# Extra full-size identity products on TensorE in the first attention loop's first steps, ahead of two gate-logit loops and ahead of an output projection

## The chip, the core and the metric

The kernel runs on one core of a Trainium2 chip. The metric is the device time of one execution in microseconds (us). TensorE (PE in the profile) has two clock levels, 1.2 and 2.4 GHz; the profile shows the granted level as a share, 0.50 or 1.00. "PEld" is TensorE's loading of stationary operands, DVE is VectorE, ACT is ScalarE, POOL is GpSimd, SP is SyncE.

## What is computed

32 samples of 93 tokens (16 image patches and 77 text tokens), 192 features each, pass through two blocks:

```python
h = concat(tokenise_image(x), embed_text(x_txt))           # 32 x 93 x 192
h = h + random_feature_attention(layernorm(h))             # 12 heads of 16, 16 features, causal
h = h + moe_top2(layernorm(h))                             # 8 experts, gate logits = xn @ Wg
h = h + quantised_attention(layernorm(h))                  # 8-bit ranges, integer softmax, projection
h = h + moe_switch(layernorm(h))                           # 9 experts, one of them shared by all
```

## The kernel before

The program is a row of stages, each a block in which every engine has its own instruction list, ordered by hand and tied by semaphores; a barrier stands between stages. Most loops go over the 32 samples and are software pipelines: the helper `pipeline` emits in step j the parts of samples j, j-1, j-2 and so on, with the first steps written out and the rest in a hardware loop. The engines run in the order of their lists.

**First attention loop** (`rfm_attention`). For sample m = j-1 TensorE waits for the transposed normalised rows (`s_xnt`) and for VectorE's exponents of the sample before (`s_arg`), and forms the feature projection into the PSUM tile `p_qk` (L462, 96 or 97 rows by 93 columns, 408 columns streamed). VectorE turns `p_qk` into `arg` (L549 to L555) and signals `s_arg`. Around it in the same step stand score products (L436, 32 rows), value products (L454, 32 columns), transposes (L429, L469, L487, L497), value and output projections (L476, L503). An fp32 product shows as two MATMUL rows in the trace, a transpose as one.

**Gate logits** (`normalised_logits`), used twice: ahead of the top-2 experts (stage 1) and ahead of the routed experts (stage 3). SyncE loads the gate (three small transfers on `s_w`); VectorE works out the row scales and then the normalised rows `xn` (L637); TensorE waits for `s_w`, then per sample does two transposes into `p_x` (L615) and two products of 8 or 9 columns with the gate (L622). ScalarE copies `xn` (L595) and the transposed rows (L601), in stage 3 also a second copy of the transposed rows (L600, twice per sample). Both VectorE and TensorE wait for the same `s_w`.

**Output projection** of the quantised attention (`quantised_attention`, its sixth part). VectorE works out a range and splits the weights into three bf16 parts (L1537 to L1550, signal `s_w`); TensorE waits for `s_w`, then per sample does two bf16 transposes (L1517) and six bf16 products of 192 columns (L1526). ScalarE rounds (L1497) and copies (L1503, L1494), VectorE clamps (L1557) and takes ranges (L1561, L1562).

The last loop over routed blocks (L1907 to L1968) is not edited; some of its rows serve as prices. The constant `g.ident` is a 128x128 fp32 identity that is loaded once at the start.

Of the kernel before, what the change touches and what calls it, by code (L numbers as in the profile page):

```python
# [13 lines left out]
F32 = mybir.dt.float32  # L14
# [17 lines left out]
STEPS = 4  # L32
MAGIC = float(1.5 * 2 ** 23)
EPS_Q = 1.1920928955078125e-07
NO_TOKEN = 1000000
QC = 3
QB = H // 4 * QC
# [6 lines left out]
def at(base, k):  # L44

    return base + k
# [16 lines left out]
def wait(eng, sem, value):  # L63

    if not isinstance(value, int) or value > 0:
        eng.wait_ge(sem, value)  # L66


def pipeline(eng, steps, lags, emit, per=STEPS):

    peeled = (lags + 1) // per + 1
    for b in range(0, peeled * per, per):
        for j in range(per):
            emit(b, j, lambda lag, j=b + j: j >= lag)
    with eng.Fori(peeled, steps // per) as i:
        for j in range(per):
            emit(i * per, j, lambda lag: True)
    for j in range(lags):  # L80
        emit(steps, j, lambda lag, j=j: j < lag)


def chain(eng, sem, n, length):
# [204 lines left out]
def rfm_attention(nc, g, a):  # L289
# [8 lines left out]
    with ExitStack() as ctx:  # L298
# [36 lines left out]
        with nc.Block() as block:  # L335
# [85 lines left out]
            @block.tensor  # L421
            def _(te):
                te.wait_ge(s_w, 16 * 5)
                te.wait_ge(g.s_const, 16 * g.CONSTS)

                def feature_transposes(j, b):
                    flat = feat[:, (j - 2) % 2].rearrange("p h f -> p (h f)")
                    for t in range(b * TI, b * TI + TI):
                        last = nc.tensor.transpose(p_ft[:, b, t % TI * L:t % TI * L + L],  # L429
                                                   flat[:, 32 * G * t:32 * G * t + 32 * G], g.ident[0:L, 0:L])  # L430
                    return last

                def score_products(j, tiles):
                    for t in tiles:
                        for q in range(G):
                            last = nc.tensor.matmul(p_a[:, q, t * L:t * L + L],  # L436
                                                    feat_t[32 * q:32 * q + 32, (j - 3) % 2, TI + t],
                                                    feat_t[32 * q:32 * q + 32, (j - 3) % 2, t], start=True, stop=True)
                    return last

                def emit(base, j, has):


                    if has(3):
                        te.wait_ge(s_featt, at(base, j - 2))
                        wait(te, s_mask, at(base, j - 3))
                        score_products(j, range(0, TI // 2))
                    if has(4):
                        te.wait_ge(s_mask, at(base, j - 3))
                        te.wait_ge(s_vx, at(base, j - 3))  # L450
                        wait(te, s_hadd, at(base, j - 4))
                        for h in range(H):
                            t, q = h // 4, h % 4
                            last = nc.tensor.matmul(p_vt[32 * q:32 * q + 32, t * L:t * L + L], vx[:, (j - 4) % 4, h],  # L454
                                                    am[:, (j - 4) % 2, h // G, h % G], start=True, stop=True)
                        last.then_inc(s_vt, 1)
                    if has(1):
                        m = at(base, j - 1)
                        te.wait_ge(s_xnt, m + 1)
                        wait(te, s_arg, m)  # L460
                        for t in range(2):
                            last = nc.tensor.matmul(p_qk[0:L, 0:NQK], xn_t[0:KH + t, (j - 1) % 2, t], w_feat[0:KH + t, t],  # L462
                                                    start=t == 0, stop=t == 1)
                        last.then_inc(s_proj, 1)
                    if has(4):
                        m = at(base, j - 4)
                        te.wait_ge(s_avc, m + 1)
                        for t in range(H // 4):
                            last = nc.tensor.transpose(p_av[:, t * 128:t * 128 + 128], av[:, t], g.ident[:])  # L469
                        last.then_inc(s_av, 1)  # L470
                    if has(3):
                        score_products(j, range(TI // 2, TI)).then_inc(s_a, 1)
                    if has(1):
                        te.wait_ge(s_xnt, at(base, j))
                        for t in range(2):
                            last = nc.tensor.matmul(p_xv[0:L, 0:D], xn_t[0:KH + t, (j - 1) % 2, t], w_v[0:KH + t, t],  # L476
                                                    start=t == 0, stop=t == 1)
                        last.then_inc(s_v, 1)
                    if has(2):
                        te.wait_ge(s_feat, at(base, j - 1) * 2)  # L480
                        wait(te, s_featt, at(base, j - 2))
                        feature_transposes(j, 0)
                    if has(4):
                        te.wait_ge(s_norm, at(base, j - 3))
                        flat = att[:, (j - 4) % 2].rearrange("p h d -> p (h d)")
                        for t in range(2):
                            last = nc.tensor.transpose(p_at[:, t * L:t * L + L], flat[:, t * KH:t * KH + KH],  # L487
                                                       g.ident[0:L, 0:L])
                        last.then_inc(s_at, 1)
                    if has(2):  # L490
                        feature_transposes(j, 1).then_inc(s_ft, 1)
                    if has(0):
                        te.wait_ge(s_xn, at(base, j + 1))
                        wait(te, s_vx, at(base, j))
                        wait(te, s_xnt, at(base, j))
                        for t in range(2):
                            last = nc.tensor.transpose(p_xv[0:KH, t * L:t * L + L], xn[:, j % 2, t * KH:t * KH + KH],  # L497
                                                       g.ident[0:L, 0:L])
                        last.then_inc(s_xt, 1)
                    if has(4):  # L500
                        te.wait_ge(s_att, at(base, j - 3))
                        for t in range(2):
                            last = nc.tensor.matmul(p_o, att_t[0:KH + t, (j - 4) % 2, t], w_out[0:KH + t, t],  # L503
                                                    start=t == 0, stop=t == 1)
                        last.then_inc(s_o, 1)
                pipeline(te, B, 4, emit)
# [60 lines left out]
def normalised_logits(nc, g, a, stage, experts, gate_dram, keep_transposed):  # L567

    with ExitStack() as ctx:
# [11 lines left out]
        with nc.Block() as block:  # L581
# [23 lines left out]
            @block.tensor  # L605
            def _(te):
                te.wait_ge(s_w, 48)
                te.wait_ge(g.s_const, 16 * g.CONSTS)

                def emit(base, j, has):  # L610
                    if has(1):
                        te.wait_ge(s_xn, at(base, j))
                        wait(te, s_xnt, at(base, j - 2))
                        for t in range(2):
                            last = nc.tensor.transpose(p_x[:, (j - 1) % 2, t * L:t * L + L], xn[:, (j - 1) % 4, 64 * t:64 * t + 128],  # L615
                                                       g.ident[0:L, 0:L])
                        last.then_inc(s_xt, 1)
                    if has(2):
                        te.wait_ge(s_xnt, at(base, j - 1))
                        wait(te, s_lgc, at(base, j - 3))  # L620
                        for t in range(2):
                            last = nc.tensor.matmul(p_l[:, j % 2, 0:experts], xn_t[64 * t:128, j % 2, t],  # L622
                                                    gate[64 * t:128, t], start=t == 0, stop=t == 1)
                        last.then_inc(s_lg, 1)
                pipeline(te, B, 2, emit)
# [249 lines left out]
def quantised_attention(nc, g, a):  # L875
# [9 lines left out]
    with ExitStack() as ctx:  # L885
# [584 lines left out]
        with ExitStack() as ctx1:  # L1470
# [3 lines left out]
            w_part, w_rest = sb1("w_part", [KH + 1, 3, 2, D], BF16), sb1("w_rest", [KH + 1, 2, D])  # L1474
            ident_b, i_u = sb1("ident_b", [128, 128], BF16), sb1("i_u", [L, 2, D])
            p_x = ctx1.enter_context(nc.psum_tensor("q6_p_x", [KH, 2, 1024], BF16))
            p_u = ctx1.enter_context(nc.psum_tensor("q6_p_u", [L, 2, 512], F32))
            s_ones, s_r, s_i, s_xt, s_ot, s_u, s_uc, s_w = [sem("u_" + k) for k in "ones r i xt ot u uc w".split()]
            with nc.Block() as block:
# [26 lines left out]

                @block.tensor
                def _(te):
                    te.wait_ge(s_w, 1)

                    def emit(base, j, has):
# [582 lines left out]
```

## Time and profile before

| | us |
|---|---|
| median of 3 timed runs | 1664.99 |
| those runs | 1657.74, 1665.05, 1664.99 |
| the profiled execution | 1658.38 |
| its span, first to last instruction | 1656.5 |
| mean granted TensorE clock | 0.77 |
| PE / PEld / DVE / ACT / POOL busy, share of the span | 75% / 55% / 51% / 37% / 20% |

Busy times of the engines overlap. A stretch in which TensorE is busy all the time may be one at either clock; the granted clock must be read beside it.

### The profile page before, as it was taken

The numbers are of one execution on the slowest core, as the hardware profiler recorded it, in microseconds if no ns is written. First come the engines' busy times: TensorE is split into PE (matmuls) and PEld (weight loads), VectorE is DVE, ScalarE is ACT, GpSimd is POOL, SyncE is SP. The second block draws the span as 40 slices with busy tenths as digits, with TensorE's granted clock in tenths as the row PEclk, the third lists the DMA queues.
The fourth block names the chain that finished last, engine by engine and source line by source line (L and its number), as shares of the span: only waits on it lengthen the run. The fifth ranks groups of instructions, "written<-read, shape, count | busy, mean of one in ns | idle before, by whom it ended". The sixth has DMA issues, their size and how long they took to land. (4 is left out here: it accounts for less than half of the span.)

```text
span 1656.5 us, 29128 instructions
## 1 busy us (share of the span) xinstructions
PE 1235.1 (75%) x10025; PEld 906.0 (55%) x10026; DVE 846.0 (51%) x1978; ACT 609.6 (37%) x1286; POOL 325.4 (20%) x316
## 2 busy tenths in 40 slices
PE   6699999760099999965894436676655579999997
PEld 6466666560055556533563324455455457778886
DVE  3546666560011111126997979999967641122222
ACT  0123333330022222212333438888846541123332
POOL 0101111004770000016740000000000027014443
PEclk9759999755599999986986555555555569999999
DMA  3420000037231111111110110000000066111110
GB/s 89 157 62 1 0 0 0 2 81 171 50 73 41 45 34 42 34 38 35 43 30 26 62 46 25 22 22 19 9 1 0 1 178 165 30 39 50 52 41 1
DMA packets 83338, 75.26 MB, mean 45 GB/s; under 512 B 23474, under 2 KB 75550, under 8 KB 82558
## 3 DMA queue, kind: packets, MB, share of 16 engines
q1 hardware_dynamic: 54148, 53.72, 11.3%
q0 software_dynamic: 21120, 14.30, 3.7%
q10 hardware_dynamic: 8000, 6.32, 1.4%
q8 instruction: 42, 0.69, 0.2%
q14 instruction: 28, 0.23, 0.0%
HBM read 41.93 MB, written 26.50 MB: 41 GB/s over the span
## 5 line engine op out<-in xcount | busy, mean ns | idle before, releaser
L859 DVE TENSOR_TENSOR m_hid<-m_p_a,m_silu 128x448 f32<-128x448 f32 x64 | 40.0, 624 | 311.8 <-ACT m_silu L846 311.8
L774 POOL DMA_INDIRECT expert_in<-m_xn_all,m_to_row x64 | 83.6, 1306 | 114.1 <-issue 114.1
L806 PE MATMUL m_p_y<-m_down,m_hid 128*112 128x192 f32 x512 | 87.3, 329 | 7.1 <-DVE m_hid L859 7.1
L933 POOL DMA_INDIRECT q_got<-expert_out,from_row x64 | 83.5, 1305 | 24.8 <-issue 13.6
L806 PEld LDWEIGHTS m_p_y<-m_down,m_hid 128*112 128x112 f32 x512 | 82.3, 177 | 10.9 <-DVE m_hid L859 10.9
L1947 ACT ACTIVATE r_hid<-rb_p_h,r_own 128x128 f32<-128x128 f32 x192 | 53.0, 375 | 90.0 <-PE rb_p_h L1922 90.0
L1339 PE MATMUL q_p_r<-q_y_qk,q_minus_b 128*128 128x512 bf16 x64 | 34.8, 543 | 67.1 <-ACT q_y_qk L1307 67.1
L846 ACT ACTIVATE m_silu<-m_p_g 128x448 f32<-128x448 f32 x64 | 34.8, 543 | 130.3 <-PE m_p_g L820 130.3
L798 PE MATMUL m_p_x<-ident,m_xin 112*128 112x112 f32 x128 | 16.5, 274 | 80.4 <-DMA m_xin<-expert_in 80.4
L1626 PE MATMUL q_p_s<-q_i_qk 128*128 128x1 bf16 x64 | 12.2, 191 | 78.6 <-DVE q_i_qk L1221 58.2
L1929 PE MATMUL rb_p_y<-r_down,r_hid 128*128 x384 | 70.7, 334 | 0.0
L1918 PE MATMUL rb_p_h<-r_xt,r_own 128*128 128x128 f32 x384 | 66.9, 298 | 1.5 <-DVE r_own L1959 1.5
L615 PE MATMUL n_p_x<-ident,n_xn 93*128 93x93 f32 x128 | 36.0, 388 | 42.5 <-DVE n_xn L637 42.5
L820 PE MATMUL m_p_g<-m_xt,m_up 64*128 64x448 f32 x128 | 65.9, 595 | 0.0
L820 PE MATMUL m_p_a<-m_xt,m_up 64*128 64x448 f32 x128 | 65.9, 595 | 0.0
L1066 PE MATMUL q_p_qk<-q_xn_t,q_w_qk 96*128 96x372 f32 x192 | 64.7, 494 | 0.9 <-ACT q_xn_t L1048 0.9
L816 PE MATMUL m_p_a<-m_xt,m_up 128*128 128x448 f32 x128 | 64.5, 586 | 1.0 <-ACT m_xt L833 1.0
L1965 DVE TENSOR_TENSOR r_biased<-rb_p_y,r_b_down 128x192 f32<-128x192 f32 x32 | 11.4, 357 | 103.4 <-PE rb_p_y L1929 103.4
L1778 PE MATMUL r_p_c<-r_down,r_hid 128*93 128x192 f32 x384 | 64.1, 327 | 0.0
L1929 PEld LDWEIGHTS rb_p_y<-r_down,r_hid 128*128 128x128 f32 x384 | 61.5, 190 | 3.8
L1778 PEld LDWEIGHTS r_p_c<-r_down,r_hid 128*93 128x93 f32 x384 | 61.2, 161 | 4.2 <-issue 3.7
L798 PEld LDWEIGHTS m_p_x<-ident,m_xin 112*128 112x128 f32 x128 | 13.1, 146 | 91.0 <-DMA m_xin<-expert_in 81.3
(381 smaller groups left out, 3117.4 us busy)
## 6 DMA issues: line engine op xcount, KB each, us to landing
m_xin<-expert_in SPq DMA_DIRECT2D x16, 336.0 KB, 3.3
expert_out<-m_y ACTq DMA_DIRECT2D x16, 336.0 KB, 2.8
r_down<-in_down SPq DMA_DIRECT2D x9, 576.0 KB
expert_in<-a_zero SPq DMA_DIRECT2D x5, 1024.0 KB
q_y_qk<-q_i_qk SPq DMA_DIRECT2D x32, 144.0 KB, 2.0
q_i_qk<-q_y_qk SPq DMA_DIRECT2D x32, 144.0 KB, 2.0
m_up<-in_up SPq DMA_DIRECT2D x16, 256.0 KB, 8.9
r_up<-in_up SPq DMA_DIRECT2D x18, 192.0 KB
```

The lines of the kernel that those rows point to most:

```text
L615: last = nc.tensor.transpose(p_x[:, (j - 1) % 2, t * L:t * L + L], xn[:, (j - 1) % 4, 64 * t:64 * t + 128], g.ident[0:L, 0:L])
L774: pool.indirect_dma_start(out=g.xg[:, :], out_offset=bass.IndirectOffsetOnAxis(ap=to_row[:, k, s:s + 1], axis=0), in_=g.xn_all[:, s, :], i ...
L806: last = nc.tensor.matmul(p_y[0:TILE, t // 2, t % 2 * D:t % 2 * D + D], hid[:, (j - 1) % 2, f, t * TILE:t * TILE + TILE], down[:, (j - 1) ...
L816: nc.tensor.matmul(p[:, f % 2, 0:SLOT], up[:, j % E, c, f * 128:f * 128 + 128], xt[:, j % 2, c], start=True, stop=False)
L820: last = nc.tensor.matmul(p[:, f % 2, 0:SLOT], up2[rows, j % E, f * 128:f * 128 + 128], xt[rows, j % 2, 1 - c], start=False, stop=True)
L859: nc.vector.tensor_tensor(hid[:, j % 2, f], p_a[:, f % 2, 0:SLOT], silu[:, f % 2], ALU.mult)\
L933: pool.indirect_dma_start(out=got[:, c, k, :], out_offset=None, in_=g.yg[:, :], in_offset=bass.IndirectOffsetOnAxis(ap=g.from_row[:, c, s: ...
L1066: last = nc.tensor.matmul(p_qk[:, t % 3, 0:GS * L], w[0:KH + k, k, t * 128:t * 128 + 128], xn_t[0:KH + k, (j - 1) % 2, k], start=k == 0, s ...
L1778: last = nc.tensor.matmul(out, hid[:, (j - 1) % 2, f, r:r + L], down0[:, tile_at(f)], start=f == 0, stop=f == NF - 1)
L1918: nc.tensor.matmul(outs[c], own[:, (j - 1) % 2, f_ * 128:f_ * 128 + 128], xt[:, (j - 1) % 2, c], start=True, stop=False)
L1929: last = nc.tensor.matmul(p_y[:, j % 2, 0:D], hid[:, j % 2, k], one(down[:, :, tile_at(k)], e_m), start=k == 0, stop=k == NF - 1)
L1947: nc.scalar.activation(hid[:, (j - 1) % 2, k], p_h[:, (j - 1) % 2, k % 2, k // 2 * BLK:k // 2 * BLK + BLK], ACT.Gelu, bias=own[:, (j - 1) ...
```

## The change

A helper `run_up` issues a given number of fp32 products of the 128x128 identity with itself into a PSUM tile whose content nobody reads afterwards. It is called in three functions, four times in the program's course: in the first attention loop for the first four samples (8, 10, 10 and 8 products, into `p_qk`, between the wait for `s_arg` and the wait for `s_xnt`, which change places); in the gate-logit stage, run twice, with 18 products behind the waits for the gate and the constants (into `p_x`); and in the output projection with 18 products ahead of the wait for `s_w`, into a PSUM tile of its own.

```diff
+RUN_UP = 18
+FIRST_STEPS = (8, 10, 10, 8)
...
+def run_up(nc, g, bank, count):
+
+    for _ in range(count):
+        nc.tensor.matmul(bank[:, 0:128], g.ident[:], g.ident[:], start=True, stop=True)
...
                     if has(1):
                         m = at(base, j - 1)
+                        wait(te, s_arg, m)
+                        if isinstance(m, int) and m < len(FIRST_STEPS):
+                            run_up(nc, g, p_qk, FIRST_STEPS[m])
                         te.wait_ge(s_xnt, m + 1)
-                        wait(te, s_arg, m)
...
                 te.wait_ge(s_w, 48)
                 te.wait_ge(g.s_const, 16 * g.CONSTS)
+                run_up(nc, g, p_x[:, 1], RUN_UP)
...
+            p_run = ctx1.enter_context(nc.psum_tensor("q6_p_run", [128, 512], F32))
...
                 def _(te):
+                    run_up(nc, g, p_run, RUN_UP)
                     te.wait_ge(s_w, 1)
```

## Rows read from the trace of the kernel before

**Rows 1.** The page: granted TensorE clock, tenths, in 40 slices of the span.
```profile
PEclk9759999755599999986986555555555569999999
```
**Rows 2.** Windows: us, busy time (count) per engine, then granted clock, DMA share, GB/s.
```profile
67.00:127.00 60.00, 57.43 (x339) 37.66 (x340) 21.41 (x71) 14.46 (x38) 5.13 (x12) 0.50 0.45 146
127.50:300.00 172.50, 159.52 (x1938) 115.58 (x1941) 116.60 (x388) 67.52 (x180) 23.24 (x50) 1.00 0.00 0
304.00:308.00 4.00, 2.67 (x54) 1.83 (x53) 2.21 (x7) 0.64 (x2) 0.00 (x0) 1.00 0.01 2
308.50:312.00 3.50, 2.41 (x29) 1.49 (x28) 0.81 (x3) 0.39 (x1) 0.00 (x0) 0.50 0.00 0
322.00:357.00 35.00, 34.30 (x190) 32.65 (x190) 16.46 (x63) 18.62 (x64) 0.00 (x0) 0.50 0.00 0
1229.00:1266.00 37.00, 36.98 (x253) 36.20 (x252) 25.75 (x91) 29.15 (x93) 0.00 (x0) 0.50 0.00 1
1303.00:1339.00 36.00, 35.52 (x189) 32.88 (x189) 15.77 (x62) 26.81 (x128) 0.00 (x0) 0.50 0.00 1
```
**Rows 3.** Timeline, PE, first attention loop: start us, us, instructions, idle before.
```profile
67.15 0.52 PE L497 MATMUL a_p_xv<-ident,a_xn 93*96 93x93 f32 x2 [12.95 <-DVE a_xn L517]
68.13 3.03 PE L462 MATMUL a_p_qk<-w_feat,a_xn_t 96*93 96x408 f32 x4 [0.46 <-ACT a_xn_t L411]
...
90.59 3.03 PE L462 MATMUL a_p_qk<-w_feat,a_xn_t 96*93 96x408 f32 x4
...
101.69 3.03 PE L462 MATMUL a_p_qk<-w_feat,a_xn_t 96*93 96x408 f32 x4
...
132.17 1.61 PE L462 MATMUL a_p_qk<-w_feat,a_xn_t 96*93 96x408 f32 x4
```
**Rows 4.** Timeline, DVE, the first exponents.
```profile
71.20 0.35 DVE L549 TENSOR_REDUCE a_top<-a_p_qk 93x12 f32<-93x192 f32 x1 [3.90 <-PE a_p_qk L462]
...
72.26 0.55 DVE L555 TENSOR_TENSOR a_arg<-a_p_qk,a_top 93x384 f32<-93x384 f32 x1
```
**Rows 5.** Timeline, PE, last loop: 128-column fp32 products at the low, then high clock.
```profile
1472.72 0.80 PE L1922 MATMUL rb_p_h<-r_xt,r_own 64*128 64x128 f32 x4
...
1474.60 0.80 PE L1922 MATMUL rb_p_h<-r_xt,r_own 64*128 64x128 f32 x4
...
1500.68 0.71 PE L1918 MATMUL rb_p_h<-r_xt,r_own 128*128 128x128 f32 x4
...
1501.74 0.71 PE L1918 MATMUL rb_p_h<-r_xt,r_own 128*128 128x128 f32 x4
```
**Rows 6.** Windows around rises and falls of the granted clock.
```profile
54.30:58.90 4.60, 0.00 (x0) 0.00 (x0) 3.69 (x8) 1.28 (x1) 2.10 (x4) 1.00 0.11 25
...
770.60:775.50 4.90, 4.90 (x8) 2.86 (x9) 1.25 (x3) 0.47 (x1) 3.99 (x4) 0.50 0.20 44
776.00:780.00 4.00, 4.00 (x14) 2.41 (x13) 3.27 (x17) 1.71 (x5) 3.09 (x4) 1.00 0.21 48
820.40:823.40 3.00, 0.46 (x4) 0.35 (x4) 2.86 (x9) 0.38 (x1) 2.39 (x3) 1.00 0.19 44
...
1471.80:1478.80 7.00, 6.93 (x32) 5.39 (x32) 0.69 (x1) 1.47 (x6) 1.07 (x1) 0.53 0.26 74
```
**Rows 7.** Timelines of the gate logits of stage 1: DVE and PE.
```profile
322.08 1.25 DVE L637 TENSOR_SCALAR n_xn<-h,mean,rs 93x192 f32<-93x192 f32 x4 [0.78 <-DMA n_gate_bias<-in_gate]
...
322.61 0.85 PE L615 MATMUL n_p_x<-ident,n_xn 93*128 93x93 f32 x4 [6.28 <-DVE n_xn L637]
```
**Rows 8.** Timelines of the output projection: DVE, PE, ACT.
```profile
1221.23 0.06 DVE L1462 MEMSET q_pair<- 128x2 f32 x1 [0.34 <-PEq L1268]
...
1228.77 0.74 PE L1517 MATMUL q_p_x<-q_ident_b,q_i_o 93*96 93x93 bf16 x4 [10.08 <-DVE q_i_o L1557]
...
1234.13 0.31 ACT L1494 COPY q_y_v<-q_p_u 93x192 f32<-93x192 f32 x1 [0.16 <-PE q_p_u L1526]
```

## The prediction

> **What bounds the kernel now.** I read the granted clock of the page first: in 40 slices it is full in the middle of each dense stage and 0.5 at the start of the first loop and from the quantised attention to the last stage [rows 1]. The windows then show which of these stretches TensorE itself bounds, since only there is a higher clock worth anything. Four matter here. In the first attention loop TensorE is busy 57.4 of 60 us at 0.50 until 127, and from 127.5 to 300 it runs at 1.00; in gate logits of stage 1 it is busy 34.3 of 35 us, in those of stage 3 35.5 of 36, in the output projection 37.0 of 37, all at 0.50 [rows 2]. So a busy engine at the low clock is the bound, and being busy does not raise the clock by itself: both gate loops stay low for their whole length.
>
> What TensorE did before the clock moved: it rose after 5 to 7 us of dense products that use 64 rows or more (770.6 to past 775.5; 1471.8 to near 1478.8). Behind dense products it stayed high through 4.6 us without any (54.3 to 58.9) and through 3.0 us with 0.46 busy (820.4 to 823.4). By 308.5 it was gone in the tail of the first loop, though TensorE had been busy 2.67 of the last 4 us, mostly with 32-row and 32-column products and transposes [rows 2, 6].
>
> **Prices of the added products.** 128-column fp32 products run in the last loop at both levels. At the low clock eight passes (four with 128 rows, four with 64) start 1.88 us apart, 235 ns a pass; at the high clock 1.06 us, 133 ns [rows 5]. A product is two passes: 8 products are 16 passes, 3.8 us low or 2.1 us high; 10 are 4.7 or 2.7; 18 are 8.5 or 4.8. Identity with itself is not in the trace; I take its cost as that of these rows.
>
> **First attention loop.** A step is 11.1 us at the low clock (projections at 90.59 and 101.69 [rows 3]). At the high clock it is 6.7 us: 1938 rows in 172.5 us, 11.2 a us, and a full step has 75 MATMUL rows [rows 2]. So each step moved from low to high is worth 4.4 us. The fill, with run-ups:
> - Sample 0: transposes are over near 67.6, so the 8 products start before the projection may (68.13) and, at the low clock, end at 71.4. The clock rises 4 to 7 us after 67.6 by the rises above, at 72 to 75. The projection, 2.8 us low or 1.45 high, ends near 74 instead of 70.95.
> - Sample 1: VectorE needs from the end of a projection to the end of `arg` 1.6 us (71.20 to 72.81 [rows 4]), and the new place of the `s_arg` wait puts that in front of the run-up: 1.6 + 2.7 + 1.45 = 5.8 us from projection to projection is the least such a step can take. The swapped waits hold up nothing else: the projection needed both.
> - Samples 1 to 3 together: from the end of the first projection to that of the fourth before, 70.95 to 93.4 (90.59 + 2.82), pass 22.5 us low. At the high clock, in the ratio of the full steps, that is 13.6; the run-ups add 2.7 + 2.7 + 2.1 = 7.5, of which some 0.9 fills waits for ScalarE such as the 0.46 of [rows 3]. The fourth projection ends near 74 + 20.2 = 94.2. The run-ups are about paid back here.
> - From there four steps of 6.7 instead of 11.1, 11.1, 11.1 and 6.9: the eighth projection ends at 121.0 against 133.6 (132.17 + 1.45). Gain 12.6 us.
> Bounds: 15 if the clock rises during the first run-up; 4 if it holds only from the last run-up on.
>
> **Gate logits.** Both engines wait for the gate's transfers; VectorE starts at 322.08, the first transposes at 322.61 [rows 7]. The 18 products start with VectorE and so have 0.5 us of cover: they stand straight on the path. With the rise 5.5 us in, 23 passes are low and 13 high, 7.1 us, a delay of 6.6 (bounds 4.3, all high, and 8.0, all low). What it buys depends on how long the clock then holds over two transposes and two products of 8 columns a sample. That is light work: in 35 us of it the clock did not rise, and the tail of the first loop, busier in streamed columns, lost it. I take 4 us, between the 3.0 and the 4.6 through which it held in [rows 6]. A low step is 34.3 / 32 = 1.08 us, a high one about 0.6 (its loads and products halve). In 4 us 6.7 samples go through instead of 3.7: 3.0 x 1.08 = 3.2 back. Net 3.4 us lost in stage 1. In stage 3 a low step is 35.5 / 32 = 1.11, and ScalarE with its four copies is busy 26.8 / 32 = 0.84 us a sample, which then bounds: 4.8 samples instead of 3.6, 1.3 us back, net 5.3 lost [rows 2].
>
> **Output projection.** TensorE is idle from 1221.1 to 1228.77 while VectorE works; 7.1 us of products fit into that, so they cost nothing (0.8 us if all are low: 8.5 against 7.7) [rows 8]. If the clock is still high when the loop starts, the step falls from 37 / 32 = 1.15 us by the 0.16 that ScalarE now waits in each for TensorE, to 0.99: its own work is 29.2 / 32 = 0.91 [rows 2, 8]. I take 32 x 0.15 = 4.8 us gained (0 if the clock is gone, 5 at most). The gap before the loop is 0.4 to 2 us, shorter than the 3.0 above; its products are full streams of 192 columns on 96 rows. I put holding a little above even.
>
> **The sum.** Against the profiled execution's 1658.4: -12.6 + 3.4 + 5.3 - 4.8 = -8.7, 1649.7 us. That execution is near the lowest of the timed runs; two others lie 6.6 us above it. The low stretch of the first loop is one place where executions can differ (the same step pattern passed three times without a rise before the fourth raised the clock), and the change takes that away; if they differ elsewhere, half of their difference stays. I give 1650.
>
> **Rivals.**
> - *The gates keep the high clock throughout.* Then stage 1 is 32 x 0.6 = 19 instead of 34.5, less 6.6: 8.7 gained; stage 3 32 x 0.84 = 27 instead of 35.5, less 6.6: 2.0 gained. Total -12.6 - 8.7 - 2.0 - 4.8 = -28, 1630 us. For it: falls came after idle or thin stretches, and a gate loop is without gaps. Against: rows at 304 to 308.5. Chance 0.10. The Trainium skill, TensorE: Matmul & The Clock Gate, Part 4 (PE-mode transpose), says that transposes do not count as busy for the clock in the same way; by that rule this rival has no chance. No row here parts transposes from small products.
> - *Little comes of it (within 0.5% of the median).* The first loop gains 5 to 8 because the clock rises late in the fill, or the projection loses it, while the gates cost 8 to 12: 1657 to 1665. For it: the fill has waits for VectorE and ScalarE of 0.5 us and more. Chance 0.20.
> - *Slower.* The clock raised by the run-ups is lost again in the fill, as it was in the loop's tail, and comes back near 127 as before. The 36 products then cost up to 17 us low, some 13 of it not covered, and with 9 for the gates and nothing for the projection the time is 1658 + 22 = 1680. It decides as soon as the first loop gains less than the gates lose, 8.7 us. Against: the full step held the clock for 172 us. Chance 0.08.
>
> **Chances and range.** Forecast 0.62, the rivals 0.10, 0.20 and 0.08. About 0.5% (8 us) is what a measurement of this kernel tells from no change; the forecast and the first rival are faster by more: 0.72; 0.20 same; 0.08 slower. The forecast alone spans 1643 to 1656: 15 instead of 12.6 and the projection below, nothing from the projection above. Leaving out about a tenth on either side gives 1638 to 1662.
>
> **What the profile would show.** Right: a granted clock of 1.00 from about 73, projections some 6 us apart at first and 6.7 later, no second low stretch until 290; in the gates a run-up of 7 us with VectorE waiting, some seven samples at 0.6 and the rest at 1.08; in the projection steps of 1.0 us. Wrong: a low clock between 75 and 95, gate steps of 0.6 to the end, or a projection at 1.12 from its start.

## The result

The changed kernel takes 1644.14 us, median of 4 (1641.31 to 1647.11), against 1661.84 us for the kernel before beside it (1657.74 to 1665.05): a ratio of 0.9895, interval 0.9859 to 0.9931, about 1.05% faster. In a later series (run e12 below) it took 1644.54 us again, and there the kernel before was faster: 0.9963, 0.9932 to 0.9994. Of the 72 executions of the kernels whose first loop has no full-size products (before, e2, e3, e6, e11) 33 took over 1.5% more than the fastest of their kernel, up to 1785 us, and stand in no ratio (the profiles of e6 and e11 are of such executions), while none of the 57 executions of the kernels that have them did.

The profiled execution took 1646.24 us, with a span of 1644.4 against 1656.5. The page's line of the granted clock, 40 slices of 41 us, is to be read against [rows 1]: the second and third slices are at 8 and 9 tenths instead of 7 and 5, and the two that hold the projection (1192 to 1274) at 7 instead of 5.

```profile
PEclk9899999555599999977895555555577579979999
```

Windows of the same trace (columns as in [rows 2]: start and end, length, busy time of PE, PEld, DVE, ACT and POOL, granted clock, DMA share, GB/s):

```profile
72.50:127.00 54.50, 49.83 (x555) 36.97 (x554) 29.74 (x102) 19.69 (x51) 7.03 (x16) 1.00 0.39 120
127.50:287.00 159.50, 146.98 (x1783) 106.26 (x1784) 106.71 (x356) 62.77 (x167) 22.27 (x48) 1.00 0.00 0
316.20:321.00 4.80, 4.55 (x41) 4.04 (x40) 2.24 (x10) 3.64 (x13) 0.00 (x0) 1.00 0.00 0
322.00:348.00 26.00, 26.00 (x146) 24.91 (x145) 12.30 (x47) 13.73 (x47) 0.00 (x0) 0.50 0.00 1
1216.00:1249.50 33.50, 25.56 (x256) 21.09 (x256) 28.38 (x107) 28.71 (x95) 0.36 (x1) 1.00 0.00 0
1288.50:1294.00 5.50, 4.79 (x39) 3.99 (x38) 2.00 (x9) 4.77 (x24) 0.00 (x0) 1.00 0.00 0
1295.00:1323.60 28.60, 28.50 (x152) 26.49 (x152) 12.37 (x48) 20.84 (x99) 0.00 (x0) 0.50 0.00 0
1455.00:1471.50 16.50, 16.25 (x66) 13.50 (x67) 1.96 (x4) 3.58 (x13) 2.46 (x2) 0.50 0.17 44
```

The first loop runs at 1.00 from 72.5 on. In both gate loops the clock is full for 5 to 6 us and then 0.50 for the 26 and 29 us that are left. The projection is at 1.00 throughout; its window runs 3.8 us past the loop's end, and in the loop itself (1216.2 to 1245.7) TensorE is busy 25.5 of 29.5 us, where before it was busy all the time: it no longer bounds the loop. The last row was not foreseen: the last loop now starts with 17.1 us at the low clock (1454.7 to 1471.8), where before it was 6.8 (1472.2 to 1479.0).

Timeline of PE in the first loop, the products and the first projections, against [rows 3]:

```profile
67.24 3.68 PE L89 MATMUL a_p_qk<-ident 128*128 128x128 f32 x16
70.71 2.33 PE L472 MATMUL a_p_qk<-w_feat,a_xn_t 96*93 96x408 f32 x4
...
74.75 2.50 PE L89 MATMUL a_p_qk<-ident 128*128 128x128 f32 x20 [0.27 <-DVE a_arg L565]
77.09 1.54 PE L472 MATMUL a_p_qk<-w_feat,a_xn_t 96*93 96x408 f32 x4
...
83.62 1.54 PE L472 MATMUL a_p_qk<-w_feat,a_xn_t 96*93 96x408 f32 x4
...
91.00 1.54 PE L472 MATMUL a_p_qk<-w_feat,a_xn_t 96*93 96x408 f32 x4
...
97.63 1.61 PE L472 MATMUL a_p_qk<-w_feat,a_xn_t 96*93 96x408 f32 x4
```

The sixteen passes take 3.5 us to the start of the projection, 217 ns each, and a later run-up of twenty 2.34 us, 117 ns a pass. The fourth projection ends at 92.5 and the eighth at 119.2, against 133.6 before: 14.4 us ahead. The loop's tail loses the clock earlier (287.3 instead of 308.2), and its last product ends at 304.2 instead of 316.3: 12.1 us are left.

Timelines of PE in the gate loop of stage 1, at the products and the transposes, and of PE and ACT in the projection, against [rows 7, 8]:

```profile
309.71 6.62 PE L89 MATMUL n_p_x<-ident 128*128 128x128 f32 x36 [5.49 <-DMA n_gate_bias<-in_gate]
316.17 0.48 PE L626 MATMUL n_p_x<-ident,n_xn 93*128 93x93 f32 x4
...
320.21 0.38 PE L626 MATMUL n_p_x<-ident,n_xn 93*128 93x93 f32 x2
...
320.90 0.38 PE L626 MATMUL n_p_x<-ident,n_xn 93*128 93x93 f32 x2
...
321.81 0.57 PE L626 MATMUL n_p_x<-ident,n_xn 93*128 93x93 f32 x2
...
322.89 0.57 PE L626 MATMUL n_p_x<-ident,n_xn 93*128 93x93 f32 x2
```
```profile
1208.60 6.05 PE L89 MATMUL q_p_run<-ident 128*128 128x128 f32 x36 [2.51 <-PEq L1279]
1216.17 0.63 PE L1530 MATMUL q_p_x<-q_ident_b,q_i_o 93*96 93x93 bf16 x4 [1.52 <-DVE q_i_o L1570]
```
```profile
1226.77 0.32 ACT L1506 COPY q_y_v<-q_p_u 93x192 f32 x1
1226.98 0.55 ACT L1509 ACTIVATE q_r_o<-q_o_all,q_magic,q_cst 93x192 f32 x1
1227.43 0.31 ACT L1515 COPY q_o_t<-q_p_x 96x186 bf16<-96x186 bf16 x1
1227.74 0.32 ACT L1506 COPY q_y_v<-q_p_u 93x192 f32 x1
```

The run-up takes 6.6 us; transposes follow each other by 0.69 us while the clock holds and by 1.08 once it is lost. In the projection the run-up ends 1.5 us before the first operand comes, and ScalarE then works almost without a gap: 0.97 us from one copy of `q_y_v` to the next in these rows.

### The profile page after: what moved, and what is told of

It reads as the page before. It is cut to its first block and busy times, and to the rows that moved or that the text cites. A ratio compares the mean times of both kernels' runs of the same rounds, so it can differ in the third digit from the quotient of the medians.

```text
span 1644.4 us, 29461 instructions
## 1 busy us (share of the span) xinstructions
PE 1215.0 (74%) x10175; PEld 903.5 (55%) x10206; DVE 845.1 (51%) x1978; ACT 608.9 (37%) x1286; POOL 325.8 (20%) x316
## 5 line engine op out<-in xcount | busy, mean ns | idle before, releaser
L1351 PE MATMUL q_p_r<-q_y_qk,q_x_b 128*128 128x512 bf16 x64 | 35.6, 556 | 75.2 <-ACT q_o_all L1322 55.9
L827 PE MATMUL m_p_g<-m_xt,m_up 128*128 128x448 f32 x128 | 59.2, 544 | 0.0
```

The source lines that it names most:

```text
L827: nc.tensor.matmul(p[:, f % 2, 0:SLOT], up[:, j % E, c, f * 128:f * 128 + 128], xt[:, j % 2, c], start=True, stop=False)
```

## The experiments

Each stage's length is the difference of two ends in the timelines of the profiled executions; "gate 1" for instance goes from the last output product of the first loop to the last logits product (304.2 to 348.6 in the changed kernel), "gate 3" from the projection's last product to the last logits product, and the last loop from its first transposes to its last product. In us:

| | before | after | e1 | e2 | e3 | e4 |
|---|---|---|---|---|---|---|
| first loop ends at | 316.3 | 304.2 | 303.9 | 306.7 | 316.3 | 304.7 |
| gate 1 | 41.3 | 44.4 | 41.2 | 44.4 | 41.2 | 41.1 |
| gate 1's end to the first expert's transposes | 93.0 | 90.0 | 89.0 | 88.6 | 91.3 | 88.5 |
| projection, from the attention's end | 48.1 | 39.6 | 48.2 | 48.1 | 39.6 | 39.6 |
| gate 3 | 73.0 | 78.0 | 73.0 | 77.6 | 73.7 | 73.1 |
| last loop | 176.4 | 180.8 | 180.0 | 179.2 | 179.5 | 179.2 |

**e1 to e4: the parts alone.** e1 keeps the first loop's products alone, e2 the gates', e3 the projection's, e4 those of the loop and the projection. The edits take calls out of the changed kernel, as for e4:

```diff
                 te.wait_ge(g.s_const, 16 * g.CONSTS)
-                run_up(nc, g, p_x[:, 1], RUN_UP)
```

e1: 

> Only the first loop's products are left; the gates and the projection run as in the kernel before. Theory (the loop's gain reaches the end): the trace after has the loop's last product 12.1 us earlier than before, and nothing that stands behind it depends on when it began, so about 12 us under the kernel before, near 1650. The gates' routed loops should start 12 us earlier and step as before, the projection should run at the low clock with 1.15 us a step. Rival (what the loop gains is lost where the clock falls earlier afterwards): the gain shrinks to 4 to 8 us by the end, near 1655.

e2: 

> Only the products ahead of the two routing loops are left, with the two waits of the first loop in their changed order. Theory (each is paid for and gives back less): 3.2 us at the first and 4.6 us at the second, read from the trace after, so 7 to 8 us over the kernel before, near 1669. Rival one (the clock outlasts the run-up differently here since the loops start at other times): anything from 0 to 15 us of loss. Rival two (the products buy the clock for the loops): 28 us under the kernel before, near 1634.

e3: 

> Only the products ahead of the output projection are left. Theory (hidden run-up, and the clock holds through the loop): the loop steps 0.90 us instead of 1.15 and the gain is the 8.5 us that the trace after shows, near 1653. Rival (the clock held there only because the earlier edits shifted the loop's start): no full clock in the loop, within 2 us of the kernel before, or the 4.8 us of the prediction if it holds for part.

e4: 

> The products in the first loop and ahead of the projection, none ahead of the two routing loops. Theory (the parts add up, the gates' products are a net loss of 7.8 us in the kernel after): 1636 to 1638, about 20 us under the kernel before and 7 under the changed one. Rival (the gates' products also help what follows them, as the 3.6 us saved between the first routing loop and the projection suggest): 1641 to 1644, the same as the changed kernel.

Measured, on one chip: e1 1642.89 us (ratio 0.992, 0.9865 to 0.9974); e2 1662.2, median of four executions (1.0023, 0.9941 to 1.0106); e3 1650.0, median of five (0.9932, 0.9847 to 1.0018); e4 1636.70 (0.9877, 0.9826 to 0.9929). The ratios are wide because the kernel before ran 1646.5 to 1665.0 there; those of e2 and e3 don't exclude no change, and the times of e1 and e2 lie 7 us under the ones expected, e3's 3. So the times of e1 to e3 alone decide little, and the table has to: each part has nearly one price in every kernel that has it. The projection's products take 8.5 us off in each of the three kernels that have them, the gates' add 3.1 and 4.6 to 5.0 in each that has them, and e4, without the gates', is 7.4 us under the changed kernel. The way from gate 1 to the first expert, 3 us shorter in the changed kernel, is shorter in the kernels without the gates' products too (88.5 to 91.3). So that is no gain of theirs, and e4's rival falls. So does e3's: the projection held the clock with its loop starting 9.6 us later than in the changed kernel.

e2's loop has no product, and its profile shows one way in which the kernel before can vary. Windows of e2's first loop:

```profile
67.00:95.00 28.00, 24.31 (x115) 14.38 (x115) 7.54 (x26) 6.89 (x17) 2.58 (x6) 0.50 0.96 311
96.00:127.00 31.00, 28.47 (x357) 20.87 (x356) 21.84 (x73) 12.73 (x34) 3.72 (x9) 1.00 0.01 2
```

Here the clock rose at 95.2, in the trace of before at 127.3, with the same products: the loop ends at 306.7 and at 316.3. Against the one the changed kernel's loop gains 2.5 us, against the other 12.1. e2's two waits stand in the changed order, but the kernel before shows two such groups by itself: of its 13 executions beside e12, nine took 1643.4 to 1648.9 us at a mean clock of 0.774 to 0.777 and four 1655.8 to 1662.2 at 0.766 to 0.770.

**e5 and e6: what raises the clock.** Both are e4 with another body of `run_up`:

```diff
 e5:
-    for _ in range(count):
-        nc.tensor.matmul(bank[:, 0:128], g.ident[:], g.ident[:], start=True, stop=True)
+    for _ in range(2 * count):
+        nc.tensor.transpose(bank[:, 0:128], g.ident[:], g.ident[:])
 e6:
-        nc.tensor.matmul(bank[:, 0:128], g.ident[:], g.ident[:], start=True, stop=True)
+        nc.tensor.matmul(bank[0:32, 0:128], g.ident[0:32, 0:32], g.ident[0:32, :], start=True, stop=True)
```

e5: 

> The loop-and-projection version, with each full-size product replaced by two transposes of the same 128x128 identity: as many instructions of 128 columns on the same array, and in the transposing form. Theory (any full 128x128 pass raises the clock, whatever its form): the clock is at 1.00 from about 71 us and from about 1211 us on, and the time is that of the loop-and-projection version, 1634 to 1638. Rival (transposing passes do not count for the clock): the granted clock stays 0.50 through the first four steps and through the projection; the first loop pays for its run-up (72 transposes at about 0.22 us with some 16 us of it exposed at most, less what waits hide), the projection steps 1.15 us again, and the time is 1650 to 1675. The Trainium skill, TensorE: Matmul & The Clock Gate, Part 4 (PE-mode transpose) says that transposes do not count as busy for the clock, which is the rival.

e6: 

> The loop-and-projection version, with the products cut to a 32x32 corner of the identity against 128 columns: the same number of instructions and columns, so about the same time in the engine, with a sixteenth of the array at work. Theory (it is the size of the products that raises the clock, since the first loop before was busy for 60 us at the low clock with its many 32-row products): no rise before about 95 to 130 us in the loop, 0.50 through the projection, and a time at or above that of the kernel before, 1655 to 1675. Rival (it is the time that TensorE is kept busy): a rise at about 71 and 1211 us and 1634 to 1638.

Measured: e5 1636.33 us (1634.28 to 1639.28; 0.9902, 0.9862 to 0.9941), as e4. Windows of e5, in the first loop and at the projection, each time during the transposes and after:

```profile
66.70:71.50 4.80, 4.80 (x20) 4.28 (x21) 0.14 (x1) 0.31 (x1) 0.00 (x0) 0.50 0.99 408
72.00:127.00 55.00, 50.33 (x559) 37.32 (x558) 30.38 (x103) 19.67 (x51) 7.01 (x16) 1.00 0.40 121
1204.00:1208.00 4.00, 4.00 (x20) 4.00 (x19) 3.07 (x14) 0.00 (x0) 0.35 (x1) 0.50 0.00 0
1211.00:1240.00 29.00, 25.09 (x254) 20.93 (x254) 25.35 (x91) 27.82 (x93) 0.00 (x0) 1.00 0.00 1
```

The transposes raise the clock near 71.8 and 1208.5, from 0.50 and as the products do; in e1, with nothing ahead of the projection, it stays at 0.50 there. The Trainium skill, TensorE: Matmul & The Clock Gate, Part 4 (PE-mode transpose) says that transposing does not count as busy in the same way; at both places of this kernel the measurement says otherwise, and it decides. What makes the gate loops, whose transposes are smaller (93x93), lose the clock was not separated.

e6 took 1665.4, 1666.7 and 1684.3 us in three executions, 1.015 (0.9994 to 1.0307), at a mean clock of 0.760 to 0.770, where e4 has 0.793: nothing gained. Windows of its profile:

```profile
66.90:72.00 5.10, 5.07 (x20) 3.50 (x21) 0.18 (x1) 0.31 (x1) 0.00 (x0) 0.50 0.98 402
127.00:446.00 319.00, 314.94 (x2158) 220.86 (x2150) 131.60 (x422) 70.97 (x195) 23.17 (x54) 0.50 0.00 0
1347.00:1353.00 6.00, 6.00 (x30) 4.73 (x29) 4.83 (x19) 0.00 (x0) 0.36 (x1) 0.50 0.00 0
1354.00:1392.00 38.00, 37.76 (x257) 36.78 (x256) 26.19 (x92) 29.77 (x94) 0.00 (x0) 0.50 0.00 1
```

TensorE is as busy with the small products as with the full ones (5.07 of 5.1 us, 6.00 of 6.00), and the clock does not move: neither behind the run-ups nor, in this execution, in 319 us of the first loop itself. At the projection the run-up takes 7.85 us and the loop 38.1, as in e1 (1211.6 to 1249.7) and before. So TensorE's busy time alone does not decide. What parts e6 from e4 is how much of the array the products use, a 32x32 corner or all of 128x128; rows and columns of it were not separated.

**e7: can the gates be saved?** e4 with the products ahead of the gates' wait for their weights, and one more behind each sample:

```diff
-                te.wait_ge(s_w, 48)
                 te.wait_ge(g.s_const, 16 * g.CONSTS)
+                run_up(nc, g, p_run, RUN_UP)
+                te.wait_ge(s_w, 48)
...
                         last.then_inc(s_lg, 1)
+                        run_up(nc, g, p_run, 1)
```

> The loop-and-projection version, with the products ahead of each routing loop put ahead of its wait for the gate's weights (3.4 us of the 7 hidden), and one full-size product behind every sample's logits. Theory (the routing loops lose the clock because their own products are too slight, and one full product a sample holds it): the clock is 1.00 through both loops, steps about 0.8 us instead of 1.08, 9 us less in each loop against 3.6 us of exposed products, so 5 us less at each and about 1626. Rival (one product a sample does not hold it): 0.50 after some 4 us again, each sample longer by a product at the low clock (0.45 us, 14 us a loop) and about 1665.

Measured: 1667.59 us (1.0102, 1.0057 to 1.0146), 31 us over e4, and over e5 on the same chip: the rival. Windows of stage 1 and the added products (L89) in its timeline:

```profile
312.00:318.00 6.00, 5.75 (x51) 5.39 (x50) 1.84 (x8) 2.93 (x11) 0.00 (x0) 1.00 0.00 0
319.00:361.00 42.00, 42.00 (x209) 40.76 (x209) 12.90 (x50) 14.83 (x51) 0.00 (x0) 0.50 0.00 0
```
```profile
316.16 0.49 PE L89 MATMUL n_p_run<-ident 128*128 128x128 f32 x2
...
317.09 0.49 PE L89 MATMUL n_p_run<-ident 128*128 128x128 f32 x2
...
324.13 0.79 PE L89 MATMUL n_p_run<-ident 128*128 128x128 f32 x2
...
325.74 0.79 PE L89 MATMUL n_p_run<-ident 128*128 128x128 f32 x2
```

A sample takes 0.93 us for the 6 us at the full clock, then 1.61. TensorE is busy all the while (42.0 of 42.0), with two full passes in each sample, and it still runs at 0.50. One product a sample doesn't hold this loop, and two would by estimate cost more than the clock gives back: 0.93 us and another 0.23 for two passes of 117 ns are 1.16, above the 1.08 of a sample at the low clock without any.

**e8: the last loop's start.** e4 with six products in the gap ahead of the first expert products:

```diff
+                        if isinstance(n, int) and n == 1:
+                            run_up(nc, g, p_y[:, 1], 6)
                         if has(1):
                             te.wait_ge(s_xtc, n)
                             te.wait_ge(s_own, n)
```

> The loop-and-projection version, with six full-size products in the last loop's fill, where TensorE waits 1.45 us for a copy of expert weights. Theory (the last loop runs its first 13 to 17 us at the low clock because the clock falls in that fill, and filling the gap holds it): no fall, or a rise some 7 us earlier, 3 to 5 us less, about 1632. Rival (the fall comes from the 2 us idle ahead of the loop, which this edit leaves): within 1 us of 1636.7.

Measured: 1631.36 us (1629.98 to 1632.49; 0.9883, 0.9843 to 0.9922), 5.0 under e5 beside it, which runs as e4 does, and 5.3 under e4. Windows of e4 and then e8 behind the gap, and e8's timeline there:

```profile
1446.60:1460.00 13.40, 13.05 (x55) 10.38 (x56) 1.73 (x3) 3.28 (x13) 2.41 (x2) 0.50 0.20 55
```
```profile
1446.60:1463.00 16.40, 16.29 (x122) 13.79 (x120) 4.35 (x8) 6.58 (x23) 4.23 (x4) 1.00 0.23 60
```
```profile
1446.12 0.63 PE L1919 MATMUL rb_p_x<-ident,r_xin 128*128 128x128 f32 x4 [2.18 <-PEq L1712]
1446.59 1.50 PE L89 MATMUL rb_p_y<-ident 128*128 128x128 f32 x12
1448.20 0.68 PE L1932 MATMUL rb_p_h<-r_xt,r_own 128*128 128x128 f32 x4
```

e4 falls to 0.50 in the gap and stays there for 13.6 us; with the gap filled (1.5 us of products where TensorE waited 1.45) there is no fall, and the loop takes 173.4 us instead of 179.2. The idle 2.18 us ahead of it did no harm.

**e9 to e12, on a third chip.** e9 is e8 with 8 products ahead of the expert loop, behind a wait for the rows' scatter, and 16 at the start of the last stage:

```diff
+                        if isinstance(n, int) and n == 0:
+                            te.wait_ge(s_sc[0], 16 * B)
+                            run_up(nc, g, p_y[:, 1], 8)
                         if has(0):
                             te.wait_ge(s_xin[j % 2], base * 8 + 16 * (j // 2 + 1))
...
+                    run_up(nc, g, p_h[:, 0], 16)
                     te.wait_ge(s_hot, 1)
```

> The version with products in the first loop, ahead of the projection and in the last loop's fill, and the same kind of product at two more places where TensorE waits for something else: 8 ahead of the first routed expert's rows (which land 4.2 us after their issue) and 16 at the start of the last stage (TensorE waits there 8.2 us for the slots). Theory (a run-up that a wait hides is free, and the products behind it run at the full clock from the start): the 7 us of TensorE work at the start of the expert loop takes 3.5, and the 6.5 us at the start of the shared expert's loop 4, so about 6 us less, 1625. Rival (at these places something else sets the pace, the transfers of rows or weights): within 2 us of 1631.

Measured: 1627.65 us (1624.58 to 1631.69; 0.9877, 0.9842 to 0.9912), 16.9 us under the changed kernel beside it (e12). Windows of e9 at the two places:

```profile
434.00:442.00 8.00, 7.00 (x23) 2.63 (x20) 1.25 (x2) 3.28 (x4) 6.48 (x6) 1.00 0.37 89
1318.00:1324.00 6.00, 5.00 (x23) 2.38 (x21) 5.31 (x23) 1.03 (x2) 0.19 (x1) 1.00 1.08 295
```

Both run-ups lie in waits, and from 1 us behind the expert loop's first transposes (432.8) and ahead of the last stage's first products (1319.3) the clock is at 1.00. From its first transposes to its last product the expert loop takes 277.4 us instead of e8's 280.2, and the last stage from its slot products to the end of the shared expert 117.5 instead of 120.3: 5.6 us together, near the 6 expected. The time by itself lies between the theory's 1625 and the rival's 1629.

e10 is e4 with one of the loop's four run-ups:

```diff
-FIRST_STEPS = (8, 10, 10, 8)
+FIRST_STEPS = (8,)
```

> The loop-and-projection version with only the eight products ahead of the first projection; the three later run-ups of the loop are left out. Theory (each of the loop's first steps leaves the engine idle for so long that the clock falls again unless it is topped up): a rise at about 72 us, a fall before the fourth step, a second rise no earlier than in the kernel before's fastest starts (95 us), and 4 to 10 us more than with all four, 1641 to 1647. Rival (one run-up starts the loop at the full clock and the loop's own work holds it): 1.00 from about 72 us on, and 1633 to 1637, since the later three run-ups also cost up to 2.4 us each.

Measured: 1629.81 us (1624.33 to 1631.95; 0.9873, 0.9826 to 0.9920), 6.9 under e4, which ran on the chip of e1 to e3: the rival. Its first projections in PE's timeline, and windows of the loop:

```profile
68.31 3.17 PE L89 MATMUL a_p_qk<-ident 128*128 128x128 f32 x16
71.33 1.54 PE L472 MATMUL a_p_qk<-w_feat,a_xn_t 96*93 96x408 f32 x4
...
74.80 1.58 PE L472 MATMUL a_p_qk<-w_feat,a_xn_t 96*93 96x408 f32 x4 [0.49 <-ACT a_xn_t L419]
...
79.97 1.61 PE L472 MATMUL a_p_qk<-w_feat,a_xn_t 96*93 96x408 f32 x4
...
85.53 1.61 PE L472 MATMUL a_p_qk<-w_feat,a_xn_t 96*93 96x408 f32 x4
...
92.23 1.61 PE L472 MATMUL a_p_qk<-w_feat,a_xn_t 96*93 96x408 f32 x4
```
```profile
71.00:127.00 56.00, 49.92 (x565) 35.02 (x564) 33.74 (x114) 22.33 (x58) 7.98 (x18) 1.00 0.44 136
127.00:282.00 155.00, 143.02 (x1738) 103.50 (x1737) 103.53 (x346) 60.11 (x160) 21.24 (x46) 1.00 0.00 0
```

With no product behind the first eight the clock stays at 1.00 from 71 to 282. The projections of the fill are 3.5 to 5.6 us apart instead of 6.4 to 7.4, and the loop ends at 298.5 instead of e4's 304.7. The 28 products left out are 56 passes of 117 ns, 6.6 us; the 6.2 us between the ends are their price, and they bought nothing.

e11 is the kernel before with the two waits of the loop in the changed order (`s_arg` ahead of `s_xnt`), and no product.

> No product at all: only the two waits ahead of the loop's first projection stand in the changed order. Theory (both waits stand before the same products on the same engine, so their order is worth nothing): the kernel before's time, within 0.5% of its runs here. Rival (the order moves something): a difference in the loop's steps of 6.7 us at the full clock.

Measured: 1643.8 and 1662.4 us, with a ratio of 1.0116 (1.0050 to 1.0181). Against the theory's 0.5% that is a miss; but the two lie at either end of the kernel before's own 1643.4 to 1662.2 there, so two executions can't settle it. That the order costs nothing is left unproved; e2, which has it without products in the loop, shows the same step of 6.7 us as before (133.67 to 140.37).

e12: 

> The changed kernel again, on the chip of the other three, so that versions can be compared with it directly: 1641 to 1647, some 12 us over the version with products in the loop, ahead of the projection and in the last loop's fill.

Measured: 1644.54 us (1640.16 to 1657.67, 12 executions; 0.9963, 0.9932 to 0.9994), as expected. The kernel before had a median of 1647.1 us there (1643.4 to 1662.2, 13 executions).

## Why the prediction was right, step by step

- **The sum.** Forecast 1650, range 1638 to 1662, measured 1644.1. The four terms came to -8.7; in the two traces they are -12.1 + 3.1 + 5.0 - 8.5 = -12.5. The rest, 3.6 less ahead of the projection, 0.5 less in the last stage and 4.4 more in the last loop, was in no term; that it nearly cancels is luck. -12.1 is what the spans differ by, and the median lies 2.1 under the profiled execution.
- **First loop: the mechanism was right, and part of the working was not needed.** A rise at 72.3, projections 6.4 to 7.4 apart and then 6.7, and an eighth that ends at 119.2 for the 121.0 forecast. That 12.1 us are left of the 14.4 gained there, so near the 12.6, is luck in part: the tail, which lost its clock 21 us earlier, gave back 2.3 that no term had. A pass cost 217 and 117 ns, below the 235 and 133 taken from [rows 5]. What the prediction never questioned is that the fill needs a run-up at every step. Its rival "slower" rested on a clock lost in the fill; e10 shows that the fill's own products hold it.
- **Gates: right in size and in the path.** Run-ups of 6.6 and 7.0 us stand on the path, and the clock outlasts them by 5.2 and 5.6 us, where 4 was taken; in stage 1 a sample at the full clock took 0.69 us, where 0.6 was taken, and the two nearly offset each other. The rival in which the gates keep the clock is refuted twice, by the change and by e7.
- **Projection: the one mis-sized term.** The prediction let the step fall only by the 0.16 us that ScalarE waits in each, to 0.99. But 1.15 is TensorE's time and 0.91 was ScalarE's own work, both in the prediction: what goes once TensorE is the faster of the two is the difference, 0.24, or 7.7 us in 32 steps. The idle 0.16 of [rows 8] was one sample's row. The loop went from 38.0 us (1228.8 to 1266.8), 1.19 a step, to 29.5 (1216.2 to 1245.7), 0.92 a step, and the stage gained 8.5, where 4.8 was forecast and 5 was called the most. "A little above even" for the clock to hold was too cautious: it held in all traces with full-size products there.
- **The median against the profiled execution.** The prediction took the first loop's low stretch as one place where executions differ and said that the change takes that away. e2 bears it out: 95.2 or 127.3 for the rise without products, and 71 to 74 in every trace with full-size ones. It follows that the gain has no single size: 1.05% beside one set of executions of the kernel before, 0.4% beside another. Beside the nine executions of the kernel before that took up to 1648.9 us on e12's chip (median 1646.8) the change gains 2.3 us, and with e2's early rise the four terms come to 2.9. That the first set had no such execution, so that the rival "little comes of it" was not the nearer one, is luck.
- **Not foreseen: the last loop's start.** The 4.4 us lost there are not caused by any of the change's products: e1, e2, e3 and e4, each with other parts of them, all take 179.2 to 180.0, and in e11, which has none, the clock is down for 13.6 us there too (1583.4 to 1597.1). The changed kernel's own traces differ as well, 17.1 us at the low clock there and 13.6 in e12's, so the trace of before, with 6.8, was a short one. e8 shows the cause, a gap at the loop's start, and its cure.

The best kernel measured here is e9, 1627.65 us beside 1644.54 for the changed one. With e10's single run-up in its loop it would be near 1621 (1627.65 less the 6.9 between e4 and e10); that is an estimate, and it wasn't run.

## What to carry to other kernels

Products that only raise the clock are worth adding where three things hold: they lie in a wait that TensorE has anyway (the projection, the expert loop, the last loop's gap) or cost less than they return (the first eight in the first loop), the stage behind is bound by TensorE, and its own products hold the clock afterwards. Where the third fails, as in the gates, they are a net delay, and a further product in every step costs still more. Add one run-up, look whether the clock then stays, and only then add a second: three of the four in the first loop cost 6 us for nothing. Where executions of the kernel before differ, as here, compare the stages of traces and not the medians alone. To size the gain, compare TensorE's step with the step of the next engine, not with one row's wait.

## What the runs showed of the hardware

- Full transposes raise the granted clock as full products do (e5: 1.00 from near 71.8 and 1208.5), and products on a 32x32 corner, just as busy, do not (e6: 0.50 behind 3.6 and 7.85 us of them).
- A loop that is busy nearly all the time at 0.50 can stay there: busy 42.0 of 42.0 us in e7 with two full passes in each sample, 314.9 of 319 us in e6's first loop.
- The same work that does not reliably raise the clock holds it once it is raised: the first loop stays at 1.00 from 71 to 282 behind eight products (e10), and without them rose at 95.2 (e2), at 127.3 (before), or not by 430 (e11).
- A short gap cost far more than its length: 1.45 us of waiting at the start of the last loop was followed by 13.6 us at the low clock in e4, and 1.5 us of products in that gap saved 5.0 to 5.3 (e8 against e5 and e4).
